# Attention scores of a decoder layer: a folded query-key product replaced by projected queries and keys in fp32

### What does this kernel compute?

```python
def _L0_attn_ref(x, Q, K, V, W):            # Q, K: 64 x 128 x 16
    q = jnp.einsum('qdh,bcd->bhcq', Q, x) * sq      # sq = sqrt(64/128)
    k = jnp.einsum('qdh,bcd->bhcq', K, x) * sq
    v = jnp.einsum('vdh,bcd->bhcv', V, x) * sv
    att = jnp.einsum('bhcq,bhCq->bhcC', q, k) / d_query
    att = jnp.where(causal, att, -jnp.inf)
    p = jax.nn.softmax(att, axis=-1)
    y = jnp.einsum('bhcC,bhCv->bhcv', p, v)
    z = jnp.einsum('dvh,hcv->bcd', W, y) * ...      # shortened
x = x + _L0_attn_ref(_layernorm(x), Q, K, V, W)
x = x + _L0_xattn_ref(ctx, ctx, _layernorm(x), ...)
x = x + _L0_ffn_ref(_layernorm(x), ...)
```

### What was edited?

The folded product is gone. The weights arrive as one tile with the queries' and the keys' columns of two heads side by side, and are split into high and low parts straight from the load (ScalarE the high parts; VectorE three low parts and GpSimd one). A projection unit is still three matmuls twice over 256 columns, now queries and keys of two heads for two batch rows, and ScalarE copies it once, in fp32; VectorE's t_lo is gone. Scores are plain fp32 products over 64 rows, the two heads of a unit from the two halves of the rows into two PSUM banks, so that one call fills both banks with eight heads; it waits until the row minima have read both. Four units are projected ahead of the loop (two before), the ring holds 16 units (10 before), the scale and the sign move into the row minimum, the order of VectorE's row minima in a step changes, and VectorE takes two of four copies of the transposes (one of four before).

```diff
-    NJ = H // TH
+    NJ = NP
-    TR = NJ + 2
+    TR = 2 * NJ
...
-            A_hi = sb1("A_hi", [P, H, D], F32R)
-            A_lo = sb1("A_lo", [P, H, D], F32R)
-            t_hi = sb1("t_hi", [P, TR, TH, 2, T], F32R)
-            t_lo = sb1("t_lo", [P, TR, TH, 2, T], F32R)
+            qkw_hi = sb1("qkw_hi", [P, NP, 2, P], F32R)
+            qkw_lo = sb1("qkw_lo", [P, NP, 2, P], F32R)
+            qk_sb = sb1("qk_sb", [P, TR, 2, 2, T])
...
+        QK_CUT, QK_DVE = [0, 2, 4, NP], 3
...
-        T_FIRST = [2, 3, 1, 1, 1, 1, 2, 1, 1]
+        T_BEFORE, T_FIRST = 4, [2, 2, 0, 1, 1, 1, 2, 1, 1]
-        PT_ACT = (0, 1, 3)
+        PT_ACT = (1, 3)
...
+            for i in range(QK_DVE, NP // 2):
+                pool.wait_ge(S["qkw_hi_ok"], i + 1)
+                two = slice(2 * i, 2 * i + 2)
+                g.tensor_tensor(qkw_lo[:, two, :, :], qkw_sb[:, two, :, :], qkw_hi[:, two, :, :].bitcast(F32),
+                                ALU.subtract).then_inc(S["qkw_lo2_ok"], 1)
...
+            def high_qkw(i):
+
+                act.wait_ge(qk_in[chunk_of(i)], 32)
+                a.copy(qkw_hi[:, 2 * i:2 * i + 2, :, :], qkw_sb[:, 2 * i:2 * i + 2, :, :]) \
+                    .then_inc(S["qkw_hi_ok"], 1)
...
+            high_qkw(0)
+            high_qkw(1)
             copy_projection(("x", 0))
+            high_qkw(2)
+            high_qkw(3)
+            copy_projection(("t", 0))
+            copy_projection(("t", 1))
             act.wait_ge(S["vw_in"], 16)
...
-            def low_t(t):
...
-            def low_A(i):
...
             layer_norm_1(0)
+            low_qkw(0)
             normed_1(0)
+            low_qkw(1)
             transposed_1(0)
-            low_A(0)
-            low_A(1)
-            low_t(0)
-            low_t(1)
-            low_A(2)
-            low_A(3)
+            low_qkw(2)
...
-                dve.wait_ge(S["s_ps"], n + 1)
+                dve.wait_ge(S["s_ps"], n // 2 + 1)
...
-                                                  in1=causal[:, :], scale=1.0, scalar=3e38,
+                                                  in1=causal[:, :], scale=S_SCALE, scalar=3e38,
...
+                if n % 2 == 0 and 0 <= n + 1 < G:
+                    row_min(n + 1)
                 chain(n, 0)
                 context(n, 0)
-                if 0 <= n + 1 < G:
-                    row_min(n + 1)
...
-                for u in projections(n):
-                    if u[0] == "t":
-                        low_t(u[1])
...
                 context(n, 3)
+                if n % 2 and 0 <= n + 1 < G:
+                    row_min(n + 1)
...
-            def fold(c):
...
-            def scores(n):
-
-                b, g = divmod(n, NG)
-                pe.wait_ge(S["t_lo_ok"], NJ * (b // 2) + GH * (g + 1) // TH)
-                if n >= 2:
-                    pe.wait_ge(S["min_ok"], n - 1)
-                t = (NJ * (b // 2) + GH * g // TH) % TR
-                t_of = [x[:, t:t + GH // TH, :, b % 2, :].rearrange("p a h t -> p (a h) t") for x in (t_hi, t_lo)]
-                split_mm(ps[:, SC[n % 2], :], xnT_hi[:, b, :], xnT_lo[:, b, :], *t_of).then_inc(S["s_ps"], 1)
+            def scores(m):
+
+                b, half = divmod(m, 2)
+                first = NJ * (b // 2) + GH * half
+                pe.wait_ge(S["proj_ok"], TURN["t", first + GH - 1] + 1)
+                if m:
+                    pe.wait_ge(S["min_ok"], 2 * m)
+                for i in range(GH):
+                    unit = qk_sb[:, (first + i) % TR, :, b % 2, :]
+                    for r in range(2):
+                        rows_r = slice(r * DQ, (r + 1) * DQ)
+                        last = mm(ps[:, SC[r], i * T:(i + 1) * T], unit[rows_r, 0, :], unit[rows_r, 1, :],
+                                  start=True, stop=True)
+                last.then_inc(S["s_ps"], 1)
...
-            fold(0)
-            fold(1)
-            project(("t", 0))
-            project(("t", 1))
+            for t in range(T_BEFORE):
+                project(("t", t))
             for n in STEPS:
                 chain(n, 0)
                 context(n, 0)
-                if 0 <= n + 1 < G:
-                    scores(n + 1)
+                if n % 2 and 0 <= n + 1 < G:
+                    scores((n + 1) // 2)
```

More of the change, by code:

```diff
@@ L29, in decoder_layer @@
     H = 2 * q_w.shape[1]
-    DQ = q_w.shape[0] // 2
+    DQ = q_w.shape[2] // 2
     DV = v_w.shape[1] // H
@@ L51, in decoder_layer @@
     BIG = 1e30
-    A_SCALE = -(DQ / D) / DQ
+    S_SCALE = -(DQ / D) / DQ
     Z_SCALE = (DV / D) ** 0.5 * (D / DV) ** 0.5 / H
@@ L58, in decoder_layer @@
     VC = H * DV // NV
-    TH = 2
-    NJ = H // TH
+    NJ = NP
     NTP = B // 2 * NJ
-    TR = NJ + 2
+    TR = 2 * NJ
     LEAD = 7
@@ L140, in sb0 @@
                     return weight_phase.enter_context(nc.sbuf_tensor(name, shape, dt))
-                qw_sb = sb0("qw_sb", [P, H // 2, D])
-                kw_sb = sb0("kw_sb", [P, H // 2, D])
+                qkw_sb = sb0("qkw_sb", [P, NP, 2, P])
             yT_sb = sb1("yT_sb", [P, 2, NP, T])
@@ L190, in decoder_layer @@
         PROJ, SC, PT, YB, MB = [0, 1], [2, 3], 4, 5, [6, 7]
-        A_BANK = [PT, YB] + MB
         GATE, UP, DT, OT, OUT_B = [0, 1], [2, 3], 4, [5, 7], 6
+        QK_CUT, QK_DVE = [0, 2, 4, NP], 3
         names = """vw_in ctx_in small_in gate_in consts_ok blank_ok blank_out
-        mv1_ok rstd1_ok xn_ok xnT_lo_ok t_lo_ok A_ps A_hi_ok A_ok vw_hi_ok vw_lo_ok
+        mv1_ok rstd1_ok xn_ok xnT_lo_ok qkw_hi_ok qkw_lo_ok qkw_lo2_ok vw_hi_ok vw_lo_ok
         proj_ps proj_ok s_ps min_ok exp_ok sinv_ok pn_ok pt_ps pt_ok y_ps y_ok
@@ L204, in decoder_layer @@
         S = {n: sem(n) for n in names}
-        qk_in = [sem(f"qk_in{i}") for i in range(2)]
+        qk_in = [sem(f"qk_in{i}") for i in range(len(QK_CUT) - 1)]
         x_in = [sem(f"x_in{i}") for i in range(B // 2)]
@@ L255, in projections @@
             if n + 1 < len(T_FIRST):
-                done = 2 + sum(T_FIRST[:n + 1])
+                done = T_BEFORE + sum(T_FIRST[:n + 1])
                 uses += [("t", t) for t in range(done, done + T_FIRST[n + 1])]
@@ L271, in prepared, with chunk_of, scored_by @@
                     return i
-        USES = [("x", 0), ("t", 0), ("t", 1)] + [u for n in STEPS for u in projections(n)]
+        USES = [("x", 0)] + [("t", t) for t in range(T_BEFORE)] + [u for n in STEPS for u in projections(n)]
         TURN = {u: i for i, u in enumerate(USES)}
         PRE = {PRE_FIRST + i: i for i in range(11)}
+        def chunk_of(i):
+            return max(c for c in range(len(qk_in)) if QK_CUT[c] <= 2 * i)
+        def scored_by(t):
+            p, j = divmod(t, NJ)
+            return 4 * p + 2 + j // GH + 1
         def expert_steps(at, steps):
@@ L299, in _ @@
             load_x(0)
-            for i in range(2):
-                half = slice(i * NP // 2, (i + 1) * NP // 2)
-                sp.dma_start(kw_sb[:, half, :], k_w[:, half, :]).then_inc(qk_in[i], 16)
+            for i in range(len(qk_in)):
+                part = slice(QK_CUT[i], QK_CUT[i + 1])
+                sp.dma_start(qkw_sb[:, part, 1, :], k_w[:, part, :]).then_inc(qk_in[i], 16)
             sp.dma_start(vw_sb[:, :], v_w).then_inc(S["vw_in"], 16)
@@ L369, in _ @@
             link(g.memset(causal[:, :], 0.0))
-            g.affine_select(out=causal[:, :], in_=causal[:, :], compare_op=ALU.is_ge, fill=BIG,
+            g.affine_select(out=causal[:, :], in_=causal[:, :], compare_op=ALU.is_ge, fill=-BIG,
                             base=0, pattern=[[-1, P]], channel_multiplier=1).then_inc(S["consts_ok"], 1)
@@ L483, in _ @@
             a = nc.scalar
[L484 to L492, removed]
+            for i in range(len(qk_in)):
+                part = slice(QK_CUT[i], QK_CUT[i + 1])
+                act.dma_start(qkw_sb[:, part, 0, :], q_w[:, part, :]).then_inc(qk_in[i], 16)
+            def high_qkw(i):
+                act.wait_ge(qk_in[chunk_of(i)], 32)
+                a.copy(qkw_hi[:, 2 * i:2 * i + 2, :, :], qkw_sb[:, 2 * i:2 * i + 2, :, :]) \
+                    .then_inc(S["qkw_hi_ok"], 1)
             def copy_projection(u):
@@ L503, in copy_projection @@
                     if u[1] >= TR:
-                        p, j = divmod(u[1] - TR, NJ)
-                        act.wait_ge(S["s_ps"], NG * (2 * p + 1) + TH * j // GH + 1)
-                    dst = t_hi[:, u[1] % TR, :, :, :]
+                        act.wait_ge(S["s_ps"], scored_by(u[1] - TR))
+                    dst = qk_sb[:, u[1] % TR, :, :, :]
                 else:
@@ L566, in _ @@
                 a.copy(vw_hi[:, i * VC:(i + 1) * VC], vw_sb[:, i * VC:(i + 1) * VC]).then_inc(S["vw_hi_ok"], 1)
[L567 to L572, removed]
+            copy_projection(("t", 2))
+            copy_projection(("t", 3))
             for n in STEPS:
@@ L664, in transposed_1, with low_qkw @@
                                 ALU.subtract).then_inc(S["xnT_lo_ok"], 1)
-            def low_t(t):
[L668 to L676, removed]
```

(36 more changed lines are left out.)

### What does the profiler show before the change?

How to read it: one execution, slowest core, us unless ns; L and a number is a source line. 1 busy time by engine, 2 the same in 40 slices (tenths; PEclk the granted TensorE clock), 3 DMA queues, 4 the chain that set the end, 5 groups by cost and what they waited for, 6 DMA issues and landing times.

```text
span 255.9 us, 4827 instructions
## 1 busy us (share of the span) xinstructions
PE 200.1 (78%) x1385; PEld 168.2 (66%) x1385; DVE 162.9 (64%) x655; ACT 151.7 (59%) x508; POOL 150.1 (59%) x190
## 2 busy tenths in 40 slices
PE   5677899999786899999996986698699999871000
PEld 5565778889665778787684855467489999751000
DVE  1386878889999887977996545523777665450000
ACT  2557865889576599797976732106378786542100
POOL 3612344766976756555689774595426755567553
PEclk9999999999999999999999797579999999998555
DMA  6996000304004013000101014128002112221122
GB/s 213 339 292 153 1 4 0 123 1 137 1 21 126 11 32 125 14 22 0 34 3 31 3 34 123 32 77 275 4 3 26 19 20 18 25 26 17 17 23 20
DMA packets 16164, 15.64 MB, mean 61 GB/s; under 512 B 2847, under 2 KB 11916, under 8 KB 16140
## 3 DMA queue, kind: packets, MB, share of 16 engines
q1 hardware_dynamic: 11500, 12.43, 15.6%
q0 software_dynamic: 4352, 2.40, 7.0%
q10 hardware_dynamic: 288, 0.52, 0.7%
HBM read 10.88 MB, written 4.46 MB: 60 GB/s over the span
## 4 chain that ended last, share of the span: by engine, by line
PE 31%; DVE 20%; DMA 15%; POOL 13%; issue 10%; ACT 7%; SPq 2%; POOLq 1%; ACTq 0%; DVEq 0%
POOL out L475 10%; DMA out<-eo,dsp 9%; PE ps L922 5%; PE ps L924 4%; PE ps L923 4%; PE ps L1047 4%; PE ps L994 4%; PE ps L978 3%; DVE s_sb L702 3%; DMA vw_sb<-v_w 2%; DMA w_raw<-wdT 2%; DVE t_lo L675 2%; ACT p_sb L534 2%; PE ps L1015 2%; DVE hT_lo L884 2%
## 5 line engine op out<-in xcount | busy, mean ns | idle before, releaser
L475 POOL DMA_INDIRECT out<-eo,dsp x24 | 38.1, 1588 | 27.7 <-ACT eo L606 15.3
L457 POOL TENSOR_TENSOR p_sb<-p_sb,sinv 128x512 f32<-128x512 f32 x32 | 33.6, 1050 | 32.4 <-DVE sinv L711 32.1
L534 ACT ACTIVATE p_sb<-s_sb,smin 128x128 f32<-128x128 f32 x128 | 49.9, 398 | 0.1
L702 DVE CUSTOM_DVE_ANT_0 s_sb<-ps,causal 128x128 f32<-128x128 f32 x128 | 29.5, 286 | 3.6 <-PE ps L924 3.5
L513 ACT CAST t_hi<-ps 128x512 fp32r<-128x512 f32 x32 | 18.7, 586 | 16.6 <-PE ps L924 16.3
L896 DVE TENSOR_TENSOR hT<-ps,sg 128x324 f32<-128x324 f32 x32 | 15.8, 494 | 17.2 <-ACT sg L617 16.8
L675 DVE TENSOR_TENSOR t_lo<-ps,t_hi 128x512 fp32r<-128x512 f32 x32 | 21.7, 684 | 5.4 <-ACT t_hi L513 5.4
L534 ACT ACTIVATION_READ_ACCUMULATOR p_sb<-s_sb,smin 128x1 f32 x128 | 24.9, 195 | 0.0
L448 POOL DMA_INDIRECT dispatched_rows<-rows,slot x16 | 16.9, 1053 | 10.0 <-issue 7.7
L624 ACT CAST hT_hi<-hT 128x324 fp32r<-128x324 f32 x32 | 14.9, 465 | 12.5 <-DVE hT L896 12.2
L978 PE MATMUL ps<-ident,p_sb 128*128 128x128 f32 x128 | 19.8, 279 | 2.5 <-POOL p_sb L457 2.5
(11 more groups left out here) (168 smaller groups left out, 577.9 us busy)
## 6 DMA issues: line engine op xcount, KB each, us to landing
w_raw<-wgT SPq DMA_DIRECT2D x8, 256.0 KB, 3.6
w_raw<-wuT SPq DMA_DIRECT2D x8, 256.0 KB, 3.9
w_raw<-wdT SPq DMA_DIRECT2D x8, 256.0 KB, 3.6
dispatched_rows<-blank SPq DMA_DIRECT2D x3, 438.8 KB
dsp<-dispatched_rows SPq DMA_DIRECT2D x8, 164.5 KB
qw_sb<-q_w ACTq DMA_DIRECT2D x2, 256.0 KB, 3.7
x_sb<-x SPq DMA_DIRECT2D x4, 128.0 KB, 4.6
kw_sb<-k_w SPq DMA_DIRECT2D x2, 256.0 KB, 4.7
```

The source lines that it names most:

```text
L457: g.tensor_tensor(p_sb[:, n % 4, :, :], p_sb[:, n % 4, :, :], sinv[:, n % 4, :].unsqueeze(2).to_broadcast([P, GH, T]), ALU.mult) \
L475: pool.indirect_dma_start(out=out, out_offset=bass.IndirectOffsetOnAxis(ap=dsp[0:TILE, e, i, D + 1:D + 2].bitcast(I32), axis=0), in_=eo[0: ...
L534: last = a.activation(p_sb[:, n % 4, h, :], s_sb[:, n % 2, h, :], ACT.Exp, bias=smin[:, n % 4, h:h + 1], scale=-1.0, accum_out=ssum[:, n % ...
L702: last = v.tensor_tensor_reduce(out=s_sb[:, n % 2, h, :], in0=ps[:, SC[n % 2], h * T:(h + 1) * T], in1=causal[:, :], scale=1.0, scalar=3e3 ...
```

### What were the times without the change?

| | |
|---|---|
| time, median of 3 executions | 257.36 us (257.03 to 259.71) |
| span of the profiled execution | 255.9 us, mean granted clock 0.924 |
| TensorE matmul busy | 200.1 us (78%) |
| VectorE busy | 162.9 us (64%) |
| ScalarE busy | 151.7 us (59%) |
| GpSimd busy | 150.1 us (59%) |
| chain that ended last | PE 31%, DVE 20%, DMA 15%, POOL 13%, issue 10%, ACT 7% |

### What was expected?

The attention loop's limit alternates: TensorE in some two thirds, VectorE in a third. About 5 us and 4 us there, plus 0.5 us at the start, give 9 to 10 us saved: 248 us, range 242 to 256 us.

### Faster or slower?

The kernel now needs 8.5% more time.

The changed kernel takes 279.12 us (278.24 to 280.37) beside 257.19 us for the kernel before: slower, ratio 1.0853, 95% interval 1.079 to 1.0915. The forecast was 248 us, faster. Where an execution took over 1.5% longer than the fastest of its kernel, ratios and intervals leave it out.

A forecast was written before the change was run, and what follows sets the result against it.

The forecast's parts named there:

- VectorE is relieved of about 16 us: Attention loop: VectorE loses 21.8 us of t's low part, gains 5.4 us of transpose copies; net 0.5 us a step.
- The three-pass products take 1.38 us for eight heads and the new ones 0.9 us: Loop scores on TensorE: three passes 0.23 us apart against 16 fp32 instructions; saves 0.5 us a pair of groups, 7.5 us.
- The rate itself: Score products on TensorE: 64-row fp32 matmuls alternating between halves of the rows start 0.055 us apart, as in the fold.
- The gains of TensorE and VectorE add up to 9 to 10 us: Loop and start: about 5 us in TensorE-bound parts, 4 us in the VectorE-bound third, 0.5 us at the start.
- The rest of the loop, VectorE's order in it too, costs nothing: Attention loop: the sum to 248 us has no term for VectorE's changed order of operations.
- the experts' stage is unchanged: Stage outside the attention loop: no change counted there; the end of the loop passes its gain on.
- The way to the other side: Score calls: filling both banks idles TensorE 0.6 us in 16 calls, exponentials bunch; about 261 us; slower by over 1% 0.10.

### Why was the prediction wrong?

**The main cause.** The change put VectorE's row minimum of every odd step last in the step, behind a copy of transposes and, in every second odd step, a read of cross-attention scores, which both wait for TensorE. With that one operation back near the front of the step and everything else of the change kept, the kernel took 253.6 us instead of 279.1 us. So the late row minimum costs 25.5 us, and the rest of the change is a gain of about 4 us (ratio to the kernel before 0.9846, interval 0.9735 to 0.9958, that is 1 to 7 us). The old kernel with only its row minimum made late went from 257.7 to 267.3 us.

**How it costs.** It is a ring of waits through engines that work in order. In one step that was followed, scores lay finished in PSUM while VectorE idled 2.4 us ahead of the cross-attention read; the row minimum came 3.4 us late, ScalarE stood 2.1 us for it, and behind its four exponentials stood the cross-attention's exponential and the copy of y, for which TensorE waited up to 2.7 us at a time. Late exponentials also made VectorE wait for their sums (11.3 us over the loop, 0.7 us before) and so GpSimd for its normalisation (56.8 us instead of 32.1, and 29.9 with the row minimum early). The transposes come behind the normalisation, and late in turn they held VectorE's next copy, up to 3.3 us, which in odd steps stands ahead of the next late row minimum. In the loop ScalarE waited 31.7 us for row minima, where it had waited hardly at all, and 0.9 us once the order was restored.

**What the prediction said, step by step.**

- *VectorE is relieved of about 16 us.* Right in size: it was busy 148.5 us instead of 162.9. What that was worth was not isolated: the new order made VectorE idle just where it was needed, and with the order repaired all savings together were 4 us.
- *The three-pass products take 1.38 us for eight heads and the new ones 0.9 us: 7.5 us saved over the loop.* Both prices were too low. From first start to the next operation's start they are 1.56 us and 1.09 us, so this difference, 0.47 us, came out by luck: the sum left out that the second pass starts 0.32 us after the first and not 0.23 us, and that a call does not run at the rate of a long burst. And it left out that the new call starts 0.17 us later behind the operation ahead of it. What is left is 0.3 us a pair, about 5 us over 16 pairs. The rate itself was right: two 64-row products, one from each half of the rows, start 0.007 us apart, and the next two 0.112 us after them, in the loop as in the fold. That is the 0.112 us of one fp32 instruction over 128 rows (16 in 1.79 us in the kernel before), so the two halves overlap. The Trainium skill, "TensorEngine Tiling (Array Packing)", section "Tiling Modes", says that different tiles can load weights and multiply in parallel; these starts agree.
- *The gains of TensorE and VectorE add up to 9 to 10 us.* With the order repaired only 4 us came, so this sum was about twice too large even without the main cause. The score call explains about 2.5 us of it (5 us and not 7.5 us over the loop); the rest was not isolated.
- *The rest of the loop, VectorE's order in it too, costs nothing.* This is the step that failed. The sum priced operations and put the new order at nothing without a reason, where it cost 25.5 us. (That the experts' stage is unchanged was right: TensorE was busy 46.8 us in the last 76 us of the span before and 47.3 us after.) The diff moved the row minimum behind `chain` and `copy_pt`, and it added a second copy of four to exactly those odd steps. The way to the other side that was named, exponentials bunching behind a later row minimum, was the right mechanism, but it was given 261 us and put under a chance of 0.10 for any slower outcome, and it was tied to the two banks filled by one call. Those alone are not the cause: with the paired products kept and the row minimum early there is no loss. Whether they make a late row minimum dearer stays open (see the clock below).

**Copy and order together.** With the row minimum late, moving one copy in four back to ScalarE gave 9.6 us (269.5 us in a single execution); with it early the same move gave 0.7 us (252.9 us), within the spread. Placing the row minimum ahead of the copy but still behind the reciprocal of the sums and the chain's operations gave 262.3 us. So of the 25.5 us, about 17 go with the copy ahead of the row minimum and about 9 with the reciprocal and the chain's operations ahead of it.

**The clock.** Between 90 and 130 us the granted clock was 0.83 in the changed kernel, its stretches switching between 1.2 and 2.4 GHz, and 1.00 before. It was 1.00 again there with the row minimum early, so the new products alone do not lower it. (In 70 to 90 us it was still 0.91 then, but 1.00 once one more copy in four was on ScalarE.) Part of the 25.5 us is this: a call for the scores took 2.01 us in a slow stretch and 1.09 us in a fast one. How much of the whole it makes was not isolated. An estimate of its upper end: between 30 and 150 us about 20 us passed at 1.2 GHz (mean 0.91), and 3 us with the row minimum early (mean 0.99). If TensorE's work bound all of these 17 us, half of them, about 9 us, is what the low clock cost. One comparison gives another estimate. With three of four copies on ScalarE in both kernels, the late row minimum cost 9.6 us in the old kernel, whose clock stayed at 1.00 up to 150 us, and 16.7 us (269.5, a single execution, less 252.9) in the new one, whose clock fell to 0.83. The difference, about 7 us, may be the clock's or the pairing's.

### What carries over to other kernels?

When a diff moves an operation within an engine's program, price what now stands ahead of it: for each such operation, which engine it waits for, and what queues behind the moved one on the next engine. Put the operation whose input is ready first, and what other engines need soonest, ahead of anything that waits; here one such placement cost six times what all the rest of the change saved. When every engine is less busy than before in the same stretch, look for one late operation by the waits and the order of time, and not for a dear one.

### What was not expected of the hardware?

- The granted clock fell from 1.00 to 0.83 between 90 and 130 us with TensorE still recorded busy 17.65 of 20 us (matmuls at the low level take longer, which is in this figure), while the old kernel kept 1.00 with 15.47 of 20 us in 70 to 90 us. With the late row minimum in the old kernel, 16.48 of 20 us in 70 to 90 us, it kept 1.00 too. In the changed kernel each fall between 70 and 160 us came shortly behind a wait of TensorE of 1.9 to 2.7 us, as the one of 1.93 us that ended at 95.5 us. But a wait of 1.93 us that ended at 56.7 us brought none, nor did one of 2.8 us in the old kernel with the late row minimum. These traces do not show what decides it.
- 64-row fp32 products alternating between the two halves of the rows started two by two, 0.112 us from one two to the next, in the loop and in the fold at the start alike, the time of a single product over all rows. Around them a call of 16 was slower: 0.26 us from the start of the full-row matmul ahead of it to its first start, where the old product took 0.09 us, 0.1 us more than the rate between its first two and the next, and 0.2 us from its last start to the next operation's. Why was not isolated.
